# Scaling of the row sums fused into the subtraction of the mean, in every normalisation

**Trace summary.** How to read it: one execution, slowest core, us unless ns; L and a number is a source line. 1 busy time by engine, 2 the same in 40 slices (tenths; PEclk the granted TensorE clock), 3 DMA queues, 4 the chain that set the end, 5 groups by cost and what they waited for, 6 DMA issues and landing times.

```text
span 370.3 us, 8072 instructions
## 1 busy us (share of the span) xinstructions
PE 292.8 (79%) x3136; PEld 150.8 (41%) x3136; DVE 269.7 (73%) x515; ACT 193.4 (52%) x285; POOL 220.3 (59%) x193
## 2 busy tenths in 40 slices
PE   2573465965989989999899999999999987358940
PEld 2563465852423223333244332353333456354540
DVE  5872452768997978899848889747898456866496
ACT  2686451674547435455554455634555635346841
POOL 6860255020299578969677867874969940073063
PEclk9786596996999999999999999999999999857985
DMA  7875744000596176352294441393341000000002
GB/s 221 341 301 235 243 150 178 3 3 0 188 401 215 56 264 251 131 185 88 63 345 164 144 145 58 104 358 122 125 153 58 1 2 2 0 0 3 4 30 85
DMA packets 14845, 50.16 MB, mean 135 GB/s; under 512 B 2644, under 2 KB 3544, under 8 KB 13400
## 3 DMA queue, kind: packets, MB, share of 16 engines
q1 hardware_dynamic: 14808, 49.66, 37.5%
HBM read 48.34 MB, written 1.31 MB: 134 GB/s over the span
## 4 chain that ended last, share of the span: by engine, by line
PE 40%; DVE 16%; ACT 4%; issue 3%; DVEq 0%; ACTq 0%
PE PC L653 12%; PE PA L639 6%; PE PA L640 5%; PE PA L643 3%; PE PC L605 3%; PE PA L644 3%; DVE Wm L1350 2%; DVE stats L1155 2%; PE PC L643 2%; PE PC L644 1%; DVE stats L1162 1%; ACT Wm L960 1%; ACT regU L1020 1%; DVE stats L1156 1%; PE PC L563 1%
## 5 line engine op out<-in xcount | busy, mean ns | idle before, releaser
L1084 POOL TENSOR_TENSOR regL<-Wm 128x512 f32<-128x512 f32 x114 | 149.2, 1338 | 54.2 <-DMA Wm<-gate_rows 23.6
L960 ACT ACTIVATE Wm<-PA,inv 128x512 f32<-128x512 f32 x128 | 86.9, 687 | 84.9 <-PE PA L640 84.6
L1350 DVE SCALAR_TENSOR_TENSOR Wm<-PA,inv,Wm 128x512 f32<-128x512 f32 x86 | 62.9, 744 | 26.0 <-ACT Wm L960 22.9
L653 PE MATMUL PC<-regL,w 128*64 128x512 f32 x256 | 68.6, 617 | 2.8 <-ACT regL L914 2.8
L639 PE MATMUL PA<-regL,w1s 128*128 128x512 f16 x128 | 49.7, 388 | 0.4 <-ACT Wm L960 0.4
L640 PE MATMUL PA<-regL,w1s 128*128 128x512 f16 x128 | 49.1, 383 | 0.0
L1350 DVE SCALAR_TENSOR_TENSOR Wm<-PC,inv,Wm 128x512 f32<-128x512 f32 x42 | 31.2, 744 | 11.4 <-ACT Wm L960 10.5
L643 PE MATMUL PA<-regL,w2s 128*128 128x512 f16 x86 | 33.2, 386 | 3.4 <-DVE Wm L1350 3.4
L639 PEld LDWEIGHTS PA<-regL,w1s 128*128 128x128 f16 x128 | 12.7, 99 | 55.2 <-ACT Wm L960 44.3
L644 PE MATMUL PA<-regL,w2s 128*128 128x512 f16 x86 | 33.1, 385 | 0.0
L653 PEld LDWEIGHTS PC<-regL,w 128*64 128x64 f32 x256 | 12.9, 135 | 30.0 <-issue 22.1
(11 more groups left out here) (222 smaller groups left out, 541.3 us busy)
## 6 DMA issues: line engine op xcount, KB each, us to landing
Wm<-gate_rows SPq DMA_DIRECT2D x63, 512.0 KB, 4.6
Wm<-in_modes SPq DMA_DIRECT2D x8, 1024.0 KB, 8.0
Wm<-in_w SPq DMA_DIRECT2D x2, 1024.0 KB, 6.5
res<-in_x SPq DMA_DIRECT2D x4, 256.0 KB, 4.1
Wm<-in_pct_inv SPq DMA_DIRECT2D x1, 1024.0 KB, 7.1
out<-res SPq DMA_DIRECT2D x4, 256.0 KB, 2.5
Wm<-in_pct_fwd SPq DMA_DIRECT2D x1, 512.0 KB, 5.0
w<-in_w SPq DMA_DIRECT2D x1, 512.0 KB
```

The costliest lines, as they stand in the source:

```text
L653: last = mm(yp[C * half:C * half + C, :], w3[:, e, :], hid[(2 * it + half) % HSL], start=(e == 0), stop=(e == E0 - 1))
L960: acti(ssb[u % 4], h1p[u % 2], ACT.Silu, scale=inv[:, S_W1:S_W1 + 1]).then_inc(silu_ok, 1)
L1084: nc.gpsimd.tensor_tensor(hid[u % HSL], tsb[u % 4], gbc[it % RING][:, half * CH:(half + 1) * CH], ALU.mult).then_inc(hid_ok, 1)
L1350: v.scalar_tensor_tensor(out=tsb[u % 4], in0=h2p[u % 3], scalar=inv[:, S_W2:S_W2 + 1], in1=ssb[u % 4], op0=ALU.mult, op1=ALU.mult).then_in ...
```

**Timings so far.**

| | before |
|---|---|
| time, median of 3 | 373.79 us (371.81 to 374.1) |
| profiled execution: own time, span | 372.42 us, 370.3 us |
| busy | PE 292.8 us (79%), DVE 269.7 (73%), POOL 220.3 (59%), ACT 193.4 (52%) |
| mean granted clock of TensorE | 0.911 |
| chain that ended last, by engine | PE 40%, DVE 16%, ACT 4% |
| of it, lines of `ln_a` | L1155 2%, L1156 1% |

**Task.**

```python
def _ln_c(v, eps=1e-06):            # _ln_t is the same with eps=1e-05
    m = jnp.mean(v, axis=-1, keepdims=True)
    s = jnp.var(v, axis=-1, keepdims=True)
    return (v - m) / jnp.sqrt(s + eps)
...
x = x + _L0_conv_ref(_ln_c(x), ...)        # spherical convolution
t = t + _L0_ffn_ref(_ln_t(t), ...)         # 16 experts, top 2
x = x + _L1_conv_ref(_ln_c(x), ...)        # 3x3 convolution
t = t + _L1_ffn_ref(_ln_t(t), ...)         # 8 experts, top 2, with _layer_norm(out + x) inside
```

**Modification.** The scaling by -1/C was an instruction of its own, with a wait behind it. It becomes the first operation of the instruction that subtracts the mean; the sums, broadcast over the 64 channels, become its first operand and the source its second. The tile of sums is no longer overwritten with its scaled values.

```diff
 i = ln_set[u]
 step(v.reduce_sum(s1[i], src, X))
-step(v.tensor_scalar(s1[i], s1[i], -1.0 / C, None, ALU.mult))
-v.tensor_tensor(xc[i], src, wide(s1[i]), ALU.add).then_inc(ln_xc, 1)
+v.scalar_tensor_tensor(out=xc[i], in0=wide(s1[i]), scalar=-1.0 / C, in1=src, op0=ALU.mult,
+                       op1=ALU.add).then_inc(ln_xc, 1)
```

**After the run.** Faster: a run takes 0.88% less time than it did.

| | before | after |
|---|---|---|
| time, median of 22 | 373.58 us | 370.33 us |
| ratio after/before, 95% interval | | 0.9912 (0.989 to 0.9933) |
| profiled execution: own time, span | 372.42 us, 370.3 us | 369.22 us, 365.9 us |
| DVE busy, instructions | 269.7 us, 515 | 264.5 us, 495 |
| POOL busy | 220.3 us | 220.6 us |

What follows compares the result with a forecast made beforehand. TensorE, 90% busy, was taken to set the pace through the expert passes, with bare VectorE time counting elsewhere. Savings of 0.6, about 0.4, at most 0.4 and 0.3 were put at about 1.2 us: 373.8 to 372.6 us, range 370.8 to 374.3.

Steps and rivals of the forecast that it cites:

- the treatment of long scalings: Scalings of 0.77 us in the tail, up to 1.03 elsewhere: VectorE and GpSimd wait for each other; most moves into the fused instruction.
- The cost of the fused instruction: In each normalisation, fused instruction 0.06 us dearer than the addition, so 0.14 us saved for each instance.
- The term of the last stage: Four normalisations in the last 22 us, nearly without a gap: 4 x 0.14 = 0.6 us saved.
- the four terms: Savings: 0.6 us tail, about 0.4 for P0, X3, L2 and L3, at most 0.4 head, 0.3 surfacing among the experts.
- Its slower case: 0.7 us more in each of 20 instances, ten on the path: about 378 us; chance 0.04 of slower by over 1%.
- What lies among the experts: Most of twelve instances in the expert passes hide behind TensorE; 0.3 us for what surfaces, some of it lost.
- The strongest way to slower: Fused instruction reads its broadcast first operand slowly or blocks GpSimd longer: 0.7 us more in each of 20 instances.

**Why the prediction was wrong.**

The main cause of the gain is a wait at the head of the kernel that the change takes away. The first normalisation's scaling, a tensor_scalar of 128x8 elements, waited for GpSimd's memset, from 4.98 to 7.04 us; the fused scalar_tensor_tensor does not wait for that memset and takes 0.69 us. From the landing of the input to the first product of the next stage (the Legendre stage) it is 20.08 us before and 17.81 after. Fusing the four normalisations of the head alone gave a ratio of 0.9954 (0.992 to 0.9987) and the same short head, 17.82 us; fusing the sixteen others alone gave 0.9985 (0.9951 to 1.0019). Undoing the fusion in the first normalisation alone made the head 20.15 us long again and took most of the gain back: 0.9986 of before (0.995 to 1.0021), against 0.9912 with all twenty fused.

**The step that failed** was the treatment of long scalings: the prediction read them, rightly, as a wait between VectorE and GpSimd, but expected "most of it to move into the fused instruction rather than go". It gave the head 0.4 us at most. That the wait moves is true where GpSimd runs a tensor_tensor that reads its operands: in the last stage the scaling of the fourth group took 0.77 us, 0.60 over its usual 0.17, and the fused instruction in its place takes 1.28 us, 0.59 over its 0.69. It did not move beside GpSimd's memset, which only writes. The two cases were thrown together, and the head was not looked at by itself: its scaling of 2.06 us was longer than the 1.03 that the prediction named as the longest, from a group of rows that leaves the head's four out.

Two runs show that it is the kind of instruction that matters. With the first scaling alone turned into a tensor_tensor of the same 128x8 elements, nothing fused, it took 0.17 us in the middle of the memset, and the kernel 0.9959 of before (0.9924 to 0.9994). With VectorE's program untouched and the memset cut into six, the two scalings that met the pieces took 0.54 and 0.33 us, each until a piece had ended, and the kernel took 0.9944 (0.9907 to 0.9982). The Trainium skill, "SBUF — State Buffer", section "Who interferes with whom", has this as a rule: VectorE and GpSimd share a pair of ports; `tensor_scalar` in a 2-port mode (one that takes the shared pair as well) contends with any GpSimd instruction, while a VectorE instruction with two inputs in SBUF contends only with a GpSimd instruction that reads SBUF, "not with one that only writes it". The traces agree with that rule: 2.06 us against 0.69 beside the memset, and a wait of 0.59 us beside a reading instruction. That the small scaling ran in such a mode, no trace shows.

**The cost of the fused instruction** was put 0.06 us above the addition's, by a pair of rows with an operand in PSUM (744 and 682 ns). With both operands in SBUF it takes 692 ns, the same as the tensor_tensor. Each unhindered instance so saves 0.20 us rather than 0.14. The term of the last stage was right nonetheless, in part by luck: 0.6 us forecast for four, and 18.80 against 18.18 us found. Four times 0.20 would be 0.8 us, but part of it ended in other waits (one of 0.17 us for TensorE appears after). This 0.6 us repeats: the three traces with the last stage fused have 18.18 to 18.22 us there, the five without 18.79 to 18.82.

**The sums:** the four terms (0.6, 0.4, at most 0.4, and 0.3) make up to 1.7 us, of which the prediction took 1.2 without saying what was left off. It speaks of twelve instances within the expert passes, where seven stand; four more come right behind them and one ahead. Its slower case, ten times 0.7 us, would be nearer 380 us than 378.

**What lies among the experts** was forecast small, 0.7 us with the normalisations between the passes. From the first addition of the spherical convolution to the first residual sum of the last stage, with these twelve in it, the two traces differ by 0.32 us; but over the traces of all eight kernels this stretch runs from 267.72 to 271.84 us in no order of what is fused, so the term is neither confirmed nor refuted. **The strongest way to slower**, a slow read of the broadcast first operand or a longer hold on GpSimd, did not occur: 692 ns, and GpSimd's busy time is 220.3 us before and 220.6 after.

**How the wait reaches the next stage, and what still waits there:** GpSimd forms the reciprocal roots of the head's normalisations and then starts a second memset, of 5462 columns. It starts when the last root is done, so it starts later by what VectorE lost. On VectorE a small cast comes next, and behind it the last two of the copies whose result the first product of the Legendre stage needs. Before:

```profile
19.31 4.65 POOL L1053 MEMSET regL<- 128x5462 f32 x1
21.75 2.43 DVE L1208 CAST eye<-eye_sb 128x128 f16<-128x128 f32 x1
```

After:

```profile
16.75 4.65 POOL L1053 MEMSET regL<- 128x5462 f32 x1
18.35 3.28 DVE L1208 CAST eye<-eye_sb 128x128 f16<-128x128 f32 x1
```

The memset ends at 23.96 us before and 21.40 after, the cast at 24.18 and 21.63, and the product starts at 24.34 and 21.73. In all eight traces the cast, 2.43 to 3.29 us long by when it starts, ends 0.08 to 0.23 us after this memset, and the product starts 0.18 to 0.38 us after it. So the head still ends in a wait that looks like the one removed, after the change too; what cutting or moving this memset would bring, no run tests.

The transfers move with the head as well: by the kernel's code five of the eight loads of the spectral weights are issued only when TensorE has transposed the four input tiles. The load of the convolution's weights, behind them in the same queue, is issued at 36.60 us before and 33.87 after. That all of the head's 2.3 us reaches the end is not shown: with the head's four alone fused the kernel took 1.7 us less by the ratio, 0.5 to 3.0 by its interval.

**What stays open:** how the rest of the gain is made up. The head's 2.27 us and the last stage's 0.6 us are 2.9 us of 3.25, whose interval is 2.5 to 4.1 us; what is left for the twelve in between, 0.4 us, can't be told from nothing. The two profiled executions differ by more, 3.5 us at the first addition of the spherical convolution: 0.34 us of it is the landing of the input, 2.27 the head, and 0.91 a stretch on which the change does not act and which took 52.23 to 55.94 us in the traces of the eight kernels.

**What to carry to other kernels.**

Before pricing an instruction that is removed or replaced, look at each of its instances against its usual time, and for every long one at what GpSimd does then: a short tensor_scalar on the critical path can cost as much as the GpSimd instruction under way still has to run. Replacing it with a form that has two tensor inputs frees it from memsets, not from GpSimd instructions that read. Where it has to stay, cutting a long GpSimd memset into pieces bounds the wait (ratio 0.9944 here, with no change on VectorE), and where the first instance is freed, check that the wait does not merely fall on the next one, and look for further memsets beside the same chain: here VectorE's last work in the head ends with a second one in all eight traces.

Before crediting a stage with the difference of two traces, compare a stretch that the change does not touch: here one such stretch of 54 us differed by up to 3.7 us between the traces of eight kernels.

**What the runs showed of the hardware.**

A wait can pass from one instruction to the next of its kind: with the first scaling freed, the second took 0.85 us (first one a tensor_tensor) or 1.09 us (first one fused) instead of 0.17, and both times ended within 0.03 us of the memset's end.

TensorE's granted clock around 60 us differs between executions of like kernels, and with it the time of the same matmuls by more than a microsecond. The first 64 matmuls of line 528 in the timeline of TensorE, before:

```profile
62.58 4.93 PE L528 MATMUL PC<-regG,regU 128*64 128x128 f32 x64
```

After:

```profile
58.63 3.71 PE L528 MATMUL PC<-regG,regU 128*64 128x128 f32 x64
```

With the first normalisation alone left unfused:

```profile
60.67 4.95 PE L528 MATMUL PC<-regG,regU 128*64 128x128 f32 x64
```

With all but the head's four fused:

```profile
60.68 3.74 PE L528 MATMUL PC<-regG,regU 128*64 128x128 f32 x64
```

Busy times and granted clock of the stretch of these matmuls before, and below it after (columns: PE, PEld, DVE, ACT and POOL busy, PEclk, DMA share, GB/s):

```profile
62.60:67.60 5.00, 5.00 (x69) 4.83 (x66) 3.05 (x4) 1.48 (x4) 0.22 (x1) 0.75 0.23 56
```

```profile
58.60:62.40 3.80, 3.80 (x73) 3.60 (x66) 3.06 (x3) 1.44 (x4) 0.00 (x0) 1.00 0.26 75
```

The mean granted clock was 0.75 in the first, so part of these 5 us lay below the upper level of 2.4 GHz, and 1.00 in the second; the same 64 matmuls took 1.22 us longer. The last two of the four kernels reach them at the same time, at 60.67 and 60.68 us, and still differ by 1.21 us. TensorE had been idle ahead of its previous group for 5.03 us before, and for 3.66 us with the first normalisation alone unfused, against 4.48 us after, so the length of that one pause does not tell which way it goes.

The microsecond need not reach the end. Behind these matmuls, up to the first addition of the spherical convolution, from 67.44 to 78.51 us before and from 62.28 to 74.99 after, it is 11.07 us in the kernel before and 12.71 in the one after (where TensorE waits 0.71 us for ScalarE at a place where it did not before): there the slow matmuls were made good, and more. The last two of the four kernels, 1.2 us apart behind the matmuls and 3.10 us apart at that addition (79.62 and 76.52 us), come to the last addition of all within 0.08 us of each other (365.55 and 365.63). So a difference inside a single pair of traces can be put down to the change only where other traces, or the repeated times, bear it out.
